# A vision tower's transformer tail: weight splits and single tokens inside the attention loop, norms in pairs

**Profile.** The page is one execution under the profiler, slowest core; times in us unless marked ns, Lnnn a source line. Parts: engine busy times, 40 slices in busy tenths (PEclk is TensorE's granted clock), DMA queues, the critical chain, the costliest instruction groups (busy, mean ns, idle before and its releaser), DMA issues.

```text
span 1163.7 us, 31066 instructions; the slowest of 8 cores (1153.4 to 1163.7 us)
## 1 busy us (share of the span) xinstructions
PE 903.9 (78%) x12953; PEld 588.8 (51%) x12953; DVE 578.4 (50%) x1083; ACT 634.5 (55%) x1118; POOL 495.6 (43%) x737
## 2 busy tenths in 40 slices
PE   5339988797879887988899879898793783966847
PEld 2115667676667665766677653332121352545723
DVE  4255556764576555666565542323103567356357
ACT  1246657664665666655666569598890521532230
POOL 3884458843587545676534342223200610420010
PEclk9999589997999999899999889798996555555557
DMA  6277796978796878777877745344412000000000
GB/s 160 61 144 132 172 178 132 164 132 175 162 150 113 162 163 155 164 141 122 149 139 139 140 108 138 93 113 112 118 30 70 1 1 1 1 1 1 1 0 10
DMA packets 216320, 120.67 MB, mean 104 GB/s; under 512 B 183586, under 2 KB 184914, under 8 KB 216180
## 3 DMA queue, kind: packets, MB, share of 16 engines
q1 hardware_dynamic: 216180, 118.68, 50.2%
HBM read 61.60 MB, written 10.89 MB: 62 GB/s over the span
## 4 chain that ended last, share of the span: by engine, by line
PE 42%; ACT 19%; DVE 14%; issue 11%; DMA 7%; POOL 4%; SPq 3%; ACTq 0%; DVEq 0%; POOLq 0%
PE bank L203 17%; ACT dev L739 5%; DVE dev L891 4%; ACT rows L798 3%; DMA rows<-hidden 3%; PE bank L1321 3%; PE bank L629 3%; ACT squares L728 3%; DVE half_inv L873 2%; PE bank L493 2%; PE bank L591 2%; PE bank L616 2%; POOL hidden L1106 1%; DMA scale<-rstd_dram 1%; PE bank L644 1%
## 5 line engine op out<-in xcount | busy, mean ns | idle before, releaser
L1106 POOL TENSOR_TENSOR hidden<-dev,hidden 128x512 f16<-128x512 f32 x160 | 188.8, 1180 | 339.6 <-ACT hidden L745 339.6
L739 ACT ACTIVATE dev<-dev,shift,gain 128x512 f32<-128x512 f32 x160 | 130.8, 817 | 175.8 <-DVE dev L891 175.0
L883 DVE TENSOR_SCALAR dev<-bank,bias 128x512 f32<-128x512 f32 x160 | 119.6, 748 | 196.6 <-PE bank L203 196.0
L891 DVE TENSOR_TENSOR dev<-dev,scale 128x512 f32<-128x512 f32 x160 | 131.0, 819 | 93.2 <-DMA scale<-rstd_dram 92.5
L728 ACT ACTIVATE squares<-dev 128x512 f32<-128x512 f32 x160 | 99.6, 622 | 59.8 <-DVE dev L883 59.5
L203 PE MATMUL bank<-fwd_y,rows 128*128 128x52 f16 x1536 | 104.8, 229 | 15.3 <-DMA rows<-hidden 12.6
L493 PE MATMUL bank<-squares,mean_sel 128*32 128x64 f32 x2560 | 78.1, 246 | 49.3 <-ACT squares L728 46.0
L203 PE MATMUL bank<-hidden,conv_w 128*128 128x512 f16 x384 | 115.4, 412 | 0.0
L203 PE MATMUL bank<-inv_y,half_inv 104*128 104x256 f16 x768 | 114.9, 290 | 0.0
L203 PEld LDWEIGHTS bank<-inv_y,half_inv 104*128 104x128 f16 x768 | 97.7, 147 | 33.1 <-issue 9.1
L203 PEld LDWEIGHTS bank<-fwd_y,rows 128*128 128x128 f16 x1536 | 99.5, 168 | 20.5 <-DMA rows<-hidden 11.1
(11 more groups left out here) (264 smaller groups left out, 1562.4 us busy)
## 6 DMA issues: line engine op xcount, KB each, us to landing
scale<-rstd_dram SPq DMA_DIRECT2D x160, 256.0 KB, 4.1
mix_w<-in_mix_w SPq DMA_DIRECT2D x16, 624.0 KB, 6.3
mix_w<-hidden SPq DMA_DIRECT2D x132, 64.0 KB, 2.0
rstd_dram<-rstd SPq DMA_DIRECT2D x160, 32.0 KB
spec_dram<-stage SPq DMA_DIRECT2D x32, 156.0 KB, 3.3
mixed<-spec_dram SPq DMA_DIRECT2D x16, 312.0 KB, 3.4
variants<-hidden SPq DMA_DIRECT2D x60, 64.0 KB, 2.0
rows<-hidden SPq DMA_TRANSPOSE x128
```

What stands on the lines that cost most here:

```text
L739: act.activation(chunk, chunk, ACT.Gelu if 1 <= P < LAYERS else ACT.Identity, bias=shift[:, P:P + 1], scale=gain[:, P:P + 1]).then_inc(s[" ...
L883: dve.tensor_scalar(dev_chunk(g, t), conv_bank(g, t)[:], 1 / W_SCALE, bias[:, P:P + 1], ALU.mult, ALU.add).then_inc(s["dev_ready"], 1)
L891: dve.tensor_tensor(d, d, scale[n % SCALES][:], ALU.mult).then_inc(s["normed"], 1)
L1106: pool.tensor_tensor(state[:, QCOLS + t * CHUNK:QCOLS + (t + 1) * CHUNK], dev_chunk(g, t), state[:, t * CHUNK:(t + 1) * CHUNK], ALU.subtra ...
```

**Old kernel.**

- time, median of 3 runs: 1161.81 us (1160.83 to 1166.8)
- profiled execution: 1165.47 us, span of its slowest core 1163.7 us
- spans of the 8 cores: 1153.4 to 1163.7 us
- tail, from the load of the tokens on (core 7): 880.3 us to the end

**Task.**

```python
h = tower(x); h = concatenate([cls_tok, h], axis=1)                  # (128, 65, 64)
h = h + L0_attn(layernorm(h))   # windows of 64 tokens, 8 heads, relative bias; token 65 alone in a padded window
h = h + L0_ffn(layernorm(h))    # own layernorm with gamma, beta; top 2 of 8 experts, exact gelu
h = h + L1_attn(layernorm(h))   # rmsnorm * g_pre, linear attention, rmsnorm * g_out, + its own input
h = h + L1_ffn(layernorm(h))    # gelu, softmax gate, best of 8 experts

def layernorm(x):  return (x - mean(x)) / sqrt(var(x) + 1e-5)
def rmsnorm(x, g): return x / maximum(norm(x), 1e-12) * g * 8
```

**Change tried.** It does seven things. The splitting of the expert weights moves from ahead of the attention loop into its turns, and GpSimd's part of it to the last four turns. Loads of ScalarE's function tables are asked for ahead of their first use. The single tokens are computed in turns 1 to 5. Two layer norms in a row become one with a changed epsilon; a layer norm and an rms norm in a row become one centring and one root over both variances. Gamma, beta and `g_pre` are put on as the transposed tiles are copied out. The residual sum and centring ahead of the linear attention go chunk by chunk behind the experts' sums; normed tiles are handed over in three groups. `g_out` is multiplied on by GpSimd, and two additions move to other places.

```diff
     def turn_pe(pe, stage):
-        pe.wait_ge(s["x_ready"], stage + 1)
         for f in range(len(TURNS)):
             n = stage * len(TURNS) + f
+            pe.wait_ge(s["x_ready"], n + 1)
...
+    a_norm = lambda o, i: nc.scalar.activation(o, i, ACT.Identity, bias=W["b_norm"][:, 1:2], scale=W["b_norm"][:, 0:1])
+    v_norm = lambda o, i: nc.vector.tensor_scalar(o, i, W["b_norm"][:, 0:1], W["b_norm"][:, 1:2], ALU.mult, ALU.add)
+    a_gain = lambda o, i: nc.scalar.activation(o, i, ACT.Copy, scale=W["c_gpre"])
+    v_gain = lambda o, i: nc.vector.tensor_scalar(o, i, W["c_gpre"], None, ALU.mult)
...
# TensorE, attention loop
+        last = xw[:, :, WIN]
+        nc.tensor.matmul(bank[2][0:D, 0:NIMG], W["a_wq"], last, ...)
...
         for n in range(NP + 2):
...
+            if n == ONE_AT + 1:
+                pe.wait_ge(s["one_prod"], 1)
+                nc.tensor.matmul(bank[2][0:NIMG, 384:384 + HEADS], one_sb[0:D, 256:256 + NIMG], ...)
+            if n == ONE_AT + 3:
+                pe.wait_ge(s["one_p"], 1)
+                nc.tensor.transpose(bank[2][0:D, 448:448 + NIMG], one_sb[0:NIMG, 384:384 + D], ...)
...
# ScalarE
-        for k in SPLITS:
-            nc.scalar.activation(W[k], W[k], ACT.Copy, scale=W_SCALE).then_inc(s["w_scaled"], 1)
-        for n, k in enumerate(SPLITS):
...
-        for k in STACKED:
...
+        act.wait_ge(s["w_in_a"], w_count["a"])
+        nc.scalar.activation(q_sums[0:1, 0:1], ident[0:1, 0:1], ACT.Exp)
         for n in range(NP + 2):
...
+            if n < len(SPLITS):
+                scale_weight(n)
+            if 1 <= n <= len(SPLITS):
+                high_weight(n - 1)
+            if n == ONE_AT + 2:
+                act.wait_ge(s["one_step"], 1)
+                nc.scalar.activation(small[0:NIMG, 128:208], small[0:NIMG, 0:80], ACT.Exp).then_inc(s["one_exp"], 1)
...
-        turn_back(act, a_copy, 1, 1)
+        turn_back(act, a_norm, 1, 1)
+        nc.scalar.activation(q_sums[0:1, 0:1], ident[0:1, 0:1], ACT.Gelu)
...
# VectorE
+        def center(dst, src, spare, ts=slice(0, NT)):
+            d, m, z = dst[:, ts], st[0][:, ts], spare[:, ts]
+            link(lambda: V.tensor_reduce(m, src[:, ts], AX.X, ALU.add))
+            link(lambda: V.scalar_tensor_tensor(out=d, in0=bc(m), scalar=-1.0 / D, in1=src[:, ts],
+                                                op0=ALU.mult, op1=ALU.add))
+            link(lambda: V.tensor_tensor(z, d, d, ALU.mult))
+            link(lambda: V.tensor_reduce(st[1][:, ts], z, AX.X, ALU.add))
+        def ready(dst, src, r):
+            for t0, k in CHUNKS:
+                do(lambda: V.tensor_tensor(dst[:, t0:t0 + k], src[:, t0:t0 + k], bc(r[:, t0:t0 + k]), ALU.mult),
+                   "x_ready")
+        def layer_norm(dst, src, spare, times=1):
+            center(dst, src, spare)
+            gain, eps = ((1.0, EPS), (1.0 + EPS, EPS * EPS))[times - 1]
+            link(lambda: V.tensor_scalar(st[1], st[1], gain / D, eps, ALU.mult, ALU.add))
+            inverse_root(st[1], st[2], st[3])
+            ready(dst, dst, st[2])
...
+            if n == ONE_AT:
+                one_product()
+            if n == ONE_AT + 1:
+                one_logits()
+            if n == ONE_AT + 2:
+                one_norm()
...
-        layer_norm(xv, hv, yv)
-        layer_norm(xv, xv, yv)
+        layer_norm(xv, hv, yv, times=2)
-        link(lambda: V.tensor_tensor(xv, xv, wide_row(W["b_gamma"], NT), ALU.mult))
-        link(lambda: V.tensor_tensor(xv, xv, wide_row(W["b_beta"], NT), ALU.add))
...
         for c, (t0, k) in enumerate(CHUNKS):
             wait("y_ps", EXPERTS * (c + 1))
             for j in range(k):
                 combine(t0 + j, bank[3 + j], t0 + j + 1)
-        wait("y_sum", 1)
-        link(lambda: V.tensor_tensor(h[:], h[:], y, ALU.add))
-        layer_norm(yv, hv, xv)
-        rms_norm(xv, yv, t3(area[2][0:ROWS, 0:XC]), W["c_gpre"])
+            wait("y_sum", t0 + k)
+            link(lambda: V.tensor_tensor(hv[:, t0:t0 + k], hv[:, t0:t0 + k], yv[:, t0:t0 + k], ALU.add))
+            center(yv, hv, xv, slice(t0, t0 + k))
+        low, high = (two_v[:, n * NT:(n + 1) * NT] for n in (0, 1))
+        link(lambda: V.tensor_scalar(low, st[1], 1.0 / D, EPS * 1e-24 / D, ALU.mult, ALU.max))
+        link(lambda: V.tensor_scalar(high, st[1], 1.0 / D, EPS, ALU.mult, ALU.add))
+        inverse_root(two_v, two_r, two_t)
+        ready(xv, yv, two_r[:, 0:NT])
...
+        wait("x_ready", 3 * len(CHUNKS))                  # behind aug_ready
+        link(lambda: V.tensor_tensor(yv, yv, bc(two_r[:, NT:2 * NT]), ALU.mult))
+        link(lambda: V.tensor_tensor(hv, hv, yv, ALU.add))
...
-        link(lambda: V.tensor_tensor(h[:], h[:], y, ALU.add))
-        rms_norm(xv, xv, yv, W["c_gout"])
+        link(lambda: V.tensor_tensor(yv, xv, xv, ALU.mult))
+        link(lambda: V.tensor_reduce(st[1], yv, AX.X, ALU.add))
+        link(lambda: V.tensor_scalar(st[1], st[1], 1e-24, 1.0 / D, ALU.max, ALU.mult))
+        inverse_root(st[1], st[2], st[3])
+        wait("gained", 1)
+        link(lambda: V.tensor_tensor(xv, t3(area[2][0:ROWS, 0:XC]), bc(st[2]), ALU.mult))
...
# GpSimd
+    LOW_AT = NP - len(w16)
-            if 1 <= n <= len(w16):
-                low_weights(list(w16)[n - 1])
+            if 0 <= n - LOW_AT < len(w16):
+                low_weights(list(w16)[n - LOW_AT])
...
+        pool.wait_ge(s["w_taken"], NG)
+        pool.tensor_tensor(t3(area[2][0:ROWS, 0:XC]), xv, wide_row(W["c_gout"], NT), ALU.mult).then_inc(s["gained"], 1)
```

More of the change, by code:

```diff
@@ L1192, in token_transformer @@
     y, y_last = area[3][0:ROWS, 0:XC], area[0][0:ROWS, 0:XC]
-    stat = sb("stat", [ROWS, 6 * NT], F32)
-    seed = sb("tok_seed", [ROWS, NT], mybir.dt.int32)
+    stat = sb("stat", [ROWS, 10 * NT], F32)
+    seed = sb("tok_seed", [ROWS, 2 * NT], mybir.dt.int32)
     small = sb("small", [128, 6 * NT * EXPERTS], F32)
@@ L1205, in token_transformer @@
         "head_rows pair_mask context_mask mem_ident expert_no ident a_wq a_wk a_wv a_wproj a_bproj a_rel "
-        "a_rel1 b_gamma b_beta b_wr b_br b_w1 b_b1 b_w2 b_b2 c_wq c_wk c_wv c_wout c_bout c_gout c_gpre "
+        "a_rel1 b_norm b_wr b_br b_w1 b_b1 b_w2 b_b2 c_wq c_wk c_wv c_wout c_bout c_gout c_gpre "
         "d_w1 d_b1 d_wg d_bg d_wd d_bd").split()}
     groups = {"all": "ident expert_no", "a": "head_rows pair_mask a_wq a_wk a_wv a_wproj a_bproj a_rel a_rel1",
-              "b": "b_gamma b_beta b_wr b_br b_w1 b_b1 b_w2 b_b2",
+              "b": "b_norm b_wr b_br b_w1 b_b1 b_w2 b_b2",
               "c": "context_mask c_wq c_wk c_wv c_wout c_bout c_gout c_gpre",
@@ L1251, in token_transformer @@
         "aug_ready kk_ps kk_exp kk_norm kk_turned kk_back vv_ps vv_back ctx_ps ctx_ready "
-        "q_ps q_max q_exp q_ready q_turned q_back lin_ps lin_back w_ps w_taken "
+        "q_ps q_max q_exp q_ready q_turned q_back lin_ps lin_back w_ps w_taken gained "
         "b_low bias_zero aug_zero w_scaled w_stacked w_high w_low x_high x_low hid_high hid_low stage_done out_done").split()}
@@ L1324, in token_transformer @@
     NP = NIMG // 2
+    ONE_AT = 1
+    one_sb = work[:, 512:1024]
     def v_bank(n):
@@ L1412, in turn_mixed @@
                                 ident).then_inc(s["mixed_turned"], 1)
+        last = xw[:, :, WIN]
+        nc.tensor.matmul(bank[2][0:D, 0:NIMG], W["a_wq"], last, start=True, stop=True)
+        nc.tensor.matmul(bank[2][0:D, 128:128 + NIMG], W["a_wk"], last, start=True, stop=True)
+        nc.tensor.matmul(bank[2][0:NIMG, 256:256 + D], last, W["a_wv"], start=True, stop=True).then_inc(s["one_ps"], 1)
         for n in range(NP + 2):
@@ L1424, in pe_program @@
                 turn_mixed(n - 2)
[L1427 to L1435, removed]
+            if n == ONE_AT + 1:
+                pe.wait_ge(s["one_prod"], 1)
+                nc.tensor.matmul(bank[2][0:NIMG, 384:384 + HEADS], one_sb[0:D, 256:256 + NIMG], W["head_rows"],
+                                 start=True, stop=True).then_inc(s["one_ps"], 1)
+            if n == ONE_AT + 3:
+                pe.wait_ge(s["one_p"], 1)
+                nc.tensor.transpose(bank[2][0:D, 448:448 + NIMG], one_sb[0:NIMG, 384:384 + D],
+                                    ident[0:NIMG, 0:NIMG]).then_inc(s["one_ps"], 1)
         pe.wait_ge(s["one_p"], 2)
@@ L1630, in act_program, with scale_weight, high_weight @@
             a_copy(kT[0:D, c * 512:(c + 1) * 512], bank[3][0:D, :]).then_inc(s["qk_act"], 1)
-        act.wait_ge(s["w_in_b"], w_count["b"])
-        act.wait_ge(s["w_in_d"], w_count["d"])
-        act.wait_ge(s["bias_zero"], len(bias16))
-        for k in SPLITS:
+        def scale_weight(n):
+            if n == 0:
+                act.wait_ge(s["w_in_b"], w_count["b"])
+                act.wait_ge(s["w_in_d"], w_count["d"])
+                act.wait_ge(s["bias_zero"], len(bias16))
+            k = SPLITS[n]
             nc.scalar.activation(W[k], W[k], ACT.Copy, scale=W_SCALE).then_inc(s["w_scaled"], 1)
-        for n, k in enumerate(SPLITS):
```

(107 more changed lines are left out.)

**After the run.** New time over old: 0.976, so faster.

The kernel after takes 1135.72 us (median of 4 runs, 1129.77 to 1138.86), against 1161.87 us before (4 runs, 1160.83 to 1166.8). The ratio is 0.976, with a 95% interval of 0.9724 to 0.9797: faster. The profiled execution took 1136.76 us, with a span of 1134.6 us on its slowest core (core 7).

What follows compares the result with a forecast made beforehand. The prediction took the last 285 us as a serial chain of TensorE stages with VectorE norms between. Savings of 5 + 4.6 + 0.9 + 9.4 + 9.6 + 2 + 0.6 = 32 us, kept as 30, gave 1132 us, range 1124 to 1142.

Steps and rivals of the forecast that it cites:

- The weight splits ahead of the loop: Start of the attention loop: ScalarE's expert weights and a table load hold up the first Exp; 5 us to save.
- the copies fit the gaps of the turns: Attention loop: moved copies fit turns of 5.48 us with 1.5 us of ScalarE's own work; worst turn adds about 3.7.
- The single tokens and the bias: Between the last value products and the projection, 4.6 us go with the single tokens; the hoisted bias gives another 0.9.
- The second pair of norms: From the first reduction behind the projection to the transposes: 15.9 us become 6.5 us, 9.4 saved.
- The third pair: Norms after the expert stage: 14.2 us become 4.6 with two chunks summed and centred behind TensorE, 9.6 saved.
- The output norm with its gain on GpSimd: Norms behind linear attention: 15.1 us become 12.4, gain on GpSimd and residual sum earlier; 2 saved after possible slowing.
- the first norm: First norm of the tail: gives 0.6 us.
- The slowing of the two engines by each other: Output norm: VectorE and GpSimd slow each other, giving back perhaps 0.7 us.
- A margin of 2 us for waits of queues in order: Whole tail: terms sum to 32 us, but 30 are kept, for waits that in-order queues add.
- The way to the other side: Tail: moved work adds about 17 us, TensorE's clock not rising 11 more: about 1163 us; chance of slower 0.02.
- the tower ahead: The part of the kernel ahead of the tail: claimed unchanged.

**Why the prediction was right, and where it missed.**

The main cause of the gain: the last 280 us of the kernel are one serial chain, in which wide VectorE norms and ScalarE copies of weights stood between TensorE's stages, and the change takes 30 us of them off it. Measured on each core from the load of the tokens to the start of the last addition, the chain went from 277.8 to 247.4 us (medians of 8 cores), and each core shows 30.1 to 31.2 us. With only the attention loop's part of the change (weight splits, single tokens and bias) it was 267.8 us, with everything but the splits and single tokens in the loop 256.7 us; so about 10 us come from the loop's part and about 20 from the norms.

Point by point, on the slowest core (core 7 before and after):

- The weight splits ahead of the loop delay the first Exp; forecast 5 us, measured 4.83. The input of the Exp was put at 0.8 us earlier without GpSimd's early weight work and came 0.56 earlier (7.51 us behind the query and key products in place of 8.07). With the splits alone put back ahead of the loop the chain up to the last stage grew by 5.1 us, while the turns of the loop hardly changed (40.04 against 40.16 us). That the copies fit the gaps of the turns was right.
- The single tokens and the bias; forecast 4.6 and 0.9, measured 4.26 and 0.98. With the tokens alone put back behind the loop: 4.0 us.
- The second pair of norms; forecast 9.4, measured 9.35. Counting passes (0.86 us) and the root's eleven links (2.3 us) was all that was needed: two norms put back cost 7.1 us, 6.75 of them in this stage, where the count gave 6.8.
- The third pair, with two chunks summed and centred behind TensorE; forecast 9.6, measured 9.14. The missing 0.5 is in a size: the last chunk's five passes were put at 1.3 us and took 1.62 us, at 0.29 us for two tiles where ten take 0.83; the root over twice as many numbers took links of 0.18 in place of 0.17 us. Centring all tiles at the end cost 2.4 us.
- The output norm with its gain on GpSimd; forecast 2, measured 2.23, and the first norm 0.6, measured 0.67. The slowing of the two engines by each other was put at 0.7 us and was 0.36 (below).
- A margin of 2 us for waits of queues in order: the stretches that gained nothing lost 1.4 us together, 0.7 of it in the expert layer. Of that, 0.4 lie between the first transposes and the first products behind them (2.94 us against 2.56), where the copies now put on gamma and beta, and about 0.3 went away when the centring was put back into one piece behind the layer.
- The way to the other side, with the moved work on the chain and the clock not rising, did not come about: the loop grew by 0.3 us, and the granted clock was 0.50 through the same stages and reached 1.00 in the last part, from the first bias product of the gated experts' output on, which took 22.6 us before and 22.7 us after. The forecast's sum for that way was also off: 17 and 11 us on top of 1132 give 1160 us, about level with the kernel before, not 1163 and slower.

Not every part was run alone: what the early table loads, GpSimd's later share of the splits, the hoisted bias, the first norm's handover in groups and the gain on GpSimd give is read from the chains only.

The step that stayed loose is the last one, from the chain to the time. The forecast was 30 us, to 1132 us; the chain gave 30 us, and the median time fell by 26.2 us, to 1135.7, within the range given. The 95% interval of that fall is 23.6 to 32.1 us, so the runs do not tell 26 from 30. The forecast took the tower ahead as unchanged. Its code is, but its length is not steady: over the eight kernels profiled here, all with the same tower, the tokens' load begins between 869.9 and 894.0 us on single cores, and the medians over the cores go from 872.9 to 883.0 us. The time is that of the slowest core, so it carries this spread: runs of the kernel after lie 9 us apart, and the kernel before had a median of 1161.9 us in one session and 1168.3 us in another. The profiled executions, 1165.47 and 1136.76 us, differ by 28.7 us, with the tower 1.2 us longer on the slowest core after. The mean over the eight cores is steadier: 1158.7 us in the profiled execution before (1158.9 over seven executions in the other session) and 1127.9 us over the four executions after, 30.8 us less. So nothing here shows a longer tower; whether anything of the change touches it (two small SBUF tiles grew) was not tried alone.

**What to carry to other kernels.**

Where stages follow each other through one result, count the chain by its own rows: passes times their length plus links times theirs gave every term here within 0.5 us. Then ask of each link whether it can be shared (one root for two norms), put on a copy that is made anyway (gains behind a transpose), done in pieces as its inputs come, or moved into an engine's idle time inside the next loop. Compare such changes on the part of the trace that they touch, core by core; a long unsteady part ahead of it hid a term of 3 us in the total.

**What the runs showed of the hardware.**

A short VectorE link waited for GpSimd. The fence is VectorE and GpSimd in order of time, kernel after, core 7, at the output norm:

```profile
1077.97 2.10 POOL L2147 TENSOR_TENSOR area<-tok_x,w_c 104x640 f32<-104x640 f32 x1 [59.97 <-DVE tok_x L2071]
1078.72 0.82 DVE L2076 TENSOR_REDUCE stat<-area 104x10 f32<-104x640 f32 x1
1079.58 0.53 DVE L2077 TENSOR_SCALAR stat<-stat 104x10 f32<-104x10 f32 x1
1080.14 0.17 DVE L1786 TENSOR_SCALAR tok_seed<-stat 104x10 int32<-104x10 int32 x1
```

The reduction beside the GpSimd multiply kept its 0.82 us, but the scalar operation on ten numbers took 0.53 us in place of the 0.17 that it took there before and that the next one takes, and ended (1080.11) just behind GpSimd (1080.07 by its row). On all eight cores it took 0.53 us and ended 0.03 us behind GpSimd's multiply. The Trainium skill, page SBUF — State Buffer, section Who interferes with whom, says that a scalar operation of VectorE in a two-port mode and GpSimd shut each other out for a whole instruction, and that a reduction never contends. The trace agrees in both: 0.53 us for the one, 0.82 us, unchanged, for the other.

Gain and shift on a copy are not quite free: VectorE's copy of 64x416 out of PSUM took 0.58 us before and 0.70 us with both put on, ScalarE's 0.51 and 0.70. The Trainium skill, page ScalarE: Activation LUTs, section What ACT_TABLE_LOAD costs, puts each per-partition pointer operand of an activation at about 93 ns; by that figure two of them would cost an estimated 0.19 us. The trace agrees for ScalarE, whose copy grew by 0.19 us.

A switch of ScalarE's table, kernel after, core 7:

```profile
901.42 0.59 ACT L1310 ACTIVATE area<-bank 64x512 f32<-64x512 f32 x1 [2.82 <-PE bank L1360]
902.03 1.28 ACT L1657 ACT_TABLE_LOAD   x1
...
903.32 0.20 ACT L1657 ACTIVATE q_sums<-w_all 1x1 f32<-1x1 f32 x1
```

From the end of the copy (902.01) to the next function are 1.31 us, all of it the load. The Trainium skill, page ScalarE: Activation LUTs, section What ACT_TABLE_LOAD costs, gives 1.28 us for the load and 2.66 us for a whole switch with its drain. The first figure agrees; for the whole this trace shows 1.31 us, and the measurement decides here.
